# Gate pass of a graph network: segment sums from fp32 products with widened one-hots instead of three bf16 pieces

## The diff under test

The message is no longer split. GpSimd copies the fp8 one-hots of a step into an fp32 buffer (`hot_wide`, two slots in memory that the stage already holds), one group after each of its two gathers, where it made `rest` and `piece2` before. TensorE runs eight products per step, fp32 one-hot by fp32 message, in place of the 24 products of fp8 one-hot by bf16 piece. VectorE's half of `piece2` is gone. The fp8 one-hot buffer is free for its next load when the copy is done, no longer when the products are.

```diff
@@ -1877,7 +1877,7 @@
 
             steps = NG // 2
             s = {n: sem(f"gate_{n}") for n in (
-                "ids", "near", "z_low", "z", "abs", "exps", "log_f", "log_s", "soft_f", "soft_s", "sig", "m", "rest", "piece2", "piece2_v",
+                "ids", "near", "z_low", "z", "abs", "exps", "log_f", "log_s", "soft_f", "soft_s", "sig", "m", "hot_wide",
                 "acc_ps", "acc_first", "acc_added", "at")}
             far_ready = [sem(f"gate_far_ready{h}") for h in range(WA)]
             near_in = [sem(f"gate_near_in{h}") for h in range(WA)]
@@ -1888,7 +1888,6 @@
             e_rows = src_e32_t.rearrange("(p g) s -> p g s", p=P)
             BH, BA = banks[0:4], banks[4:6]
             log_f, log_s = (x_.rearrange("p (t f) -> p t f", f=D) for x_ in (banks[6][:], bank_bf[:].bitcast(F32)))
-            LOW = GT
 
             with ExitStack() as stack:
                 def tiles(name, shape, dt=F32, slots=2):
@@ -1908,15 +1907,13 @@
                 soft_f = stage[:].rearrange("p j f -> p (j f)")[:, 0:TILE].rearrange("p (t f) -> p t f", f=D)
                 sig = stage_t[:].rearrange("p j f -> p (j f)")[:, 0:TILE].rearrange("p (t f) -> p t f", f=D)
                 m = tiles("m", [P, 2 * GT, D], F32, WA)
-                rest = tiles("rest", [P, 2 * GT, D])
-                piece2 = tiles("piece2", [P, 2 * GT, D], BF16)
+                WIDE = WB8 * TILE // 2 + WA * OF
+                hot_wide = [state[:, WIDE + h * 2 * TILE:WIDE + (h + 1) * 2 * TILE].rearrange("p (t n) -> p t n", n=P)
+                            for h in range(2)]
                 block = stack.enter_context(nc.Block())
 
                 def by_group(x_):
                     return x_[:].bitcast(BF16).rearrange("p (g j) n -> p g (j n)", g=2)
-
-                def top(x_):
-                    return x_[:].bitcast(BF16)[:, :, 1:2 * D:2]
 
                 def half(x_, k):
                     return x_[:].rearrange("p g (j k f) -> p (g j) k f", k=2, f=D)[:, :, k, :]
@@ -1939,7 +1936,7 @@
                                              ).then_inc(near_of_in[h % WA], 16)
                         if p := part(0):
                             h, st, n, nth = p
-                            at_least(sp, s["acc_ps"], n - WB8)
+                            at_least(sp, s["hot_wide"], 2 * (n - WB8))
                             sp.dma_start(by_group(hot[h]), hots[:, bass.ds(2 * st, 2), :]).then_inc(hot_in[h], 16)
 
                     rolling(sp, steps, WB8, 0, tick)
@@ -1956,6 +1953,10 @@
                                 ap=ids[h // WA][:, 2 * (h % WA) + g:2 * (h % WA) + g + 1], axis=0),
                         ).then_inc(far_ready[h % WA], 16)
 
+                    def widen(h, g):
+                        pool.tensor_copy(hot_wide[h % 2][:, GT * g:GT * (g + 1), :],
+                                         hot[h][:, GT * g:GT * (g + 1), :]).then_inc(s["hot_wide"], 1)
+
                     def tick(part):
                         if p := part(0):
                             h, st, n, nth = p
@@ -1966,9 +1967,10 @@
                             gather(h, 0)
                         if p := part(5):
                             h, st, n, nth = p
-                            pool.wait_ge(s["m"], n)
+                            pool.wait_ge(hot_in[h], 16 * nth)
                             at_least(pool, s["acc_ps"], n - 2)
-                            pool.tensor_tensor(rest[h % 2][:], m[h % WA][:], top(m[h % WA]), ALU.subtract).then_inc(s["rest"], 1)
+                            pool.sem_inc(turn, 1)
+                            widen(h, 0)
                         if p := part(0):
                             h, st, n, nth = p
                             if h % WA == WA - 1 and not (isinstance(st, int) and st + 1 >= steps):
@@ -1976,10 +1978,7 @@
                             pool.sem_inc(turn, 1)
                             gather(h, 1)
                         if p := part(5):
-                            h, st, n, nth = p
-                            pool.wait_ge(s["rest"], n)
-                            pool.tensor_tensor(piece2[h % 2][:, LOW:, :], rest[h % 2][:, LOW:, :], top(rest[h % 2])[:, LOW:, :],
-                                               ALU.subtract).then_inc(s["piece2"], 1)
+                            widen(p[0], 1)
 
                     take_ids(0, 0)
                     rolling(pool, steps, WB8, 5, tick)
@@ -1989,18 +1988,14 @@
                     def tick(part):
                         if p := part(6):
                             h, st, n, nth = p
-                            pe.wait_ge(hot_in[h], 16 * nth)
-                            pe.wait_ge(s["piece2"], n)
-                            pe.wait_ge(s["piece2_v"], n)
+                            pe.wait_ge(s["hot_wide"], 2 * n)
+                            pe.wait_ge(s["m"], n)
                             at_least(pe, s["acc_added"], n - 2)
                             pe.sem_inc(s["at"], 1)
-                            rows = (top(m[h % WA]), top(rest[h % 2]), piece2[h % 2][:])
                             for g in range(2):
                                 for j in range(GT):
-                                    for q in range(3):
-                                        last = pe.matmul(BA[h % 2][:, g * D:(g + 1) * D], lhsT=hot[h][:, g * GT + j, :],
-                                                         rhs=rows[q][:, g * GT + j, :], start=(j == 0 and q == 0),
-                                                         stop=(j == GT - 1 and q == 2))
+                                    last = pe.matmul(BA[h % 2][:, g * D:(g + 1) * D], lhsT=hot_wide[h % 2][:, g * GT + j, :],
+                                                     rhs=m[h % WA][:, g * GT + j, :], start=j == 0, stop=j == GT - 1)
                             last.then_inc(s["acc_ps"], 1)
                         if p := part(1):
                             h, st, n, nth = p
@@ -2042,12 +2037,6 @@
                             dve.wait_ge(s["log_s"], n)
                             dve.scalar_tensor_tensor(out=log_s, in0=half(z[h % 2], 1), scalar=0.0, in1=log_s,
                                                      op0=ALU.max, op1=ALU.add).then_inc(s["soft_s"], 1)
-                        if p := part(5):
-                            h, st, n, nth = p
-                            dve.wait_ge(s["rest"], n)
-                            at_least(dve, s["acc_ps"], n - 2)
-                            dve.tensor_tensor(piece2[h % 2][:, 0:LOW, :], rest[h % 2][:, 0:LOW, :], top(rest[h % 2])[:, 0:LOW, :],
-                                              ALU.subtract).then_inc(s["piece2_v"], 1)
                         if p := part(2):
                             h, st, n, nth = p
                             dve.wait_ge(far_ready[h % WA], 32 * ring(h, nth))
```

## The computation

```python
z = jnp.concatenate([x_i, x_j, edge_attrs], axis=-1)
h = jax.nn.sigmoid(z @ W_f + b_f) * jax.nn.softplus(z @ W_s + b_s)
message = jax.ops.segment_sum(h, source, num_segments=node_attrs.shape[0])
```

## The kernel as it stood

| | before |
|---|---|
| time, median of 3 runs | 10783.39 us (10780.36 to 10785.44) |
| profiled execution, its own time | 10772.9 us |
| span in the trace | 10771.2 us |
| granted TensorE clock, mean over the span | 0.802 |
| PE, PEld busy over the span | 7447.5 us (69%), 6339.8 us (59%) |
| DVE, ACT, POOL busy over the span | 6626.7, 5804.0, 7519.5 us |
| `rest` of the gate pass, first and last start | 7862.6 and 8783.5 us |

### Profiler output for the unedited kernel

One profiled execution on the slowest core, in us unless ns is written; L12 is line 12 of the kernel. 1 busy time (PEld: TensorE's weight loads), 2 busy tenths in 40 slices (PEclk: granted clock), 3 DMA queues, 4 the chain that ended last, 5 costly groups with the idle time before them and its releaser, 6 DMA issues. The chain is left out here.

```text
span 10771.2 us, 370369 instructions
## 1 busy us (share of the span) xinstructions
PE 7447.5 (69%) x126133; PEld 6339.8 (59%) x126134; DVE 6626.7 (62%) x16043; ACT 5804.0 (54%) x15784; POOL 7519.5 (70%) x9327
## 2 busy tenths in 40 slices
PE   6666666646587777787777877776778856445666
PEld 5444444434476666676666866666766646445565
DVE  7444444456538888447775367764389983654686
ACT  2555555556439999448886288873279952001000
POOL 2777777777648888458886488881079955774786
PEclk8555555555599999899998999997999989557767
DMA  6222222279996666585554955557999959667887
GB/s 241 70 65 70 66 70 65 66 247 330 259 358 206 203 203 202 193 296 170 169 169 114 365 178 170 169 148 220 402 289 273 275 177 344 195 194 250 291 258 200
DMA packets 1309923, 2215.99 MB, mean 206 GB/s; under 512 B 301035, under 2 KB 756988, under 8 KB 1282814
## 3 DMA queue, kind: packets, MB, share of 16 engines
q1 hardware_dynamic: 979550, 1174.10, 34.5%
q0 software_dynamic: 217824, 515.78, 16.8%
q10 hardware_dynamic: 112320, 523.03, 12.1%
HBM read 1321.38 MB, written 845.82 MB: 201 GB/s over the span
## 5 line engine op out<-in xcount | busy, mean ns | idle before, releaser
L638 POOL DMA_INDIRECT by_src<-sort_rec,slots x1560 | 1543.0, 989 | 651.2 <-issue 651.2
L1311 POOL DMA_INDIRECT NEAR<-spread_f,gather_ids_l x1368 | 1324.4, 968 | 337.4 <-issue 252.3
L1386 ACT ACTIVATE z_l<-z_l,stat_l 128x64 f32<-128x64 f32 x5472 | 1438.2, 336 | 0.0
L772 PE MATMUL bank<-hots_t 104*128 104x512 bf16 (+3 forms) x1568 | 613.1, 466 | 722.7 <-ACT junk L597 722.6
L1474 PE MATMUL bank<-m_l,NEAR 128*128 128x64 bf16 x5472 | 556.6, 193 | 526.0 <-issue 398.9
L1474 PEld LDWEIGHTS bank<-m_l,NEAR 128*128 128x128 bf16 x5472 | 491.3, 97 | 570.4 <-issue 561.3
L772 PEld LDWEIGHTS bank<-hots_t 104*128 104x128 bf16 x1568 | 217.4, 139 | 1022.0 <-ACT junk L597 834.7
L1320 POOL TENSOR_TENSOR rest_l<-m_l 128x512 f32<-128x512 f32 x684 | 716.8, 1048 | 134.3 <-DVE m_l L1374 125.8
L1486 PE MATMUL bank<-wm_diag,zr_t_l 128*128 128x128 f32 x5472 | 804.1, 291 | 0.0
L1486 PEld LDWEIGHTS bank<-wm_diag,zr_t_l 128*128 128x128 f32 x5472 | 672.1, 193 | 155.8 <-issue 155.8
L1300 POOL TENSOR_TENSOR piece_l<-rest_l 128x512 bf16<-128x512 f32 x684 | 712.2, 1041 | 60.0 <-POOL rest_l L1320 12.2
(11 more groups left out here) (384 smaller groups left out, 26661.7 us busy)
## 6 DMA issues: line engine op xcount, KB each, us to landing
spread_f<-unit_rows_a ACTq DMA_DIRECT2D x342, 512.0 KB, 5.9
hot_t_l<-dst_hots_t SPq DMA_DIRECT2D x456, 256.0 KB
NEAR<-dst_hots SPq DMA_DIRECT2D x456, 256.0 KB, 3.2
unit_hot_a<-src_hots_t SPq DMA_DIRECT2D x342, 256.0 KB, 4.1
dst_hots<-NEAR SPq DMA_DIRECT2D x228, 256.0 KB, 2.4
dst_hots_t<-hot_t_l SPq DMA_DIRECT2D x228, 256.0 KB, 2.0
NEAR<-dst_hots_t SPq DMA_DIRECT2D x114, 512.0 KB, 12.2
spread_f<-sum_unit_rows ACTq DMA_DIRECT2D x114, 512.0 KB, 6.0
```

Source lines behind the costliest of these rows:

```text
L638: pool.indirect_dma_start(out=by_src, out_offset=bass.IndirectOffsetOnAxis(ap=slots[h][:, j:j + 1], axis=0), in_=rec[h][:, j, :], in_offse ...
L772: pe.matmul(to, lhsT=cols[:, t * P:width], rhs=cols[:, 0:width], start=True, stop=False, skip_group_check=True)
L1311: pool.indirect_dma_start(out=far_in[h % WA][:, g * GT:(g + 1) * GT, :].rearrange("p j f -> p (j f)"), out_offset=None, in_=spread_f, in_o ...
L1386: last = act.activation(z[h % WA][:, t, :], z[h % WA][:, t, :], ACT.Relu, scale=stat[h % WA][:, 2, t:t + 1])
```

## On the chip

About level: a run takes 0.46% more time than it did.

The changed kernel takes 10830.06 us (median of 8 runs, 10821.65 to 10835.96) against 10780.31 us of the kernel before in the same rounds: +49.75 us, a ratio of 1.0046 with a 95% interval of 1.0035 to 1.0057.

What follows compares the result with a forecast made beforehand. TensorE was to bound the gate pass at 3.37 + 1.84 - 0.79 = 4.42 us per step, likeliest 4.49 us; 228 x (4.49 - 4.07) = +96 us, nothing outside changing, gave 10879 us, range 10850 to 10920 us.

Steps and rivals of the forecast that it cites:

- TensorE would become the limit: Gate pass: TensorE goes to 4.42 us per step, more than the 4.07 us the step lasts, and bounds the pass.
- eight fp32 products would take 1.84 us: TensorE's segment sums: eight fp32 products of 64 columns cost 1.84 us per step, replacing 24 bf16 products at 0.79 us.
- the case named for the other side: Gate pass: products overlap, TensorE stays under 3.66 us, step falls to about 3.7 us, 84 us less; chance of faster 0.05.
- the step would be 4.49 us: Gate pass: TensorE, almost without gaps, sets a step of 4.42 to 4.55 us, likeliest 4.49 us, against 4.07 us.
- an allowance for gaps: TensorE in the gate pass: from 4.42 us of work to a likeliest step of 4.49 us, running almost without gaps.
- GpSimd would end at 3.23 to 4.09 us busy per step: GpSimd in the gate pass: loses 1.05 + 0.62 us, gains two widening copies of 1.24 to 2.10 us together.
- VectorE set the step before: Gate pass before the change: VectorE, busy 3.79 us of a 4.07 us step, sets it; TensorE waits for its ACC.
- VectorE would give back its 0.42 us per step: VectorE in the gate pass: without its half of piece2, busy time falls 0.42 us to 3.37 us per step.

## Review

### Why the direction was right and the size was wrong

The main cause of the measured slowdown is TensorE's segment sums. Eight fp32 products of 128 by 128 weights take 1.88 us per step where 24 bf16 products took 0.79 us. That lifts TensorE's work to 1.88 + 1.06 + 1.35 = 4.29 us, more than the 4.06 us that a step lasted, and TensorE is then busy for 910.00 of 910.00 us at full clock. 228 steps of 4.29 - 4.06 = 0.22 us (from unrounded starts) are 51 us; +49.75 us was measured.

- That TensorE would become the limit: right. With ten products instead of eight the step grew by the 0.44 us that the two took, and the time by about another 103 us; with four it fell to 17.5 us under the kernel before. With GpSimd's widening copies cut to a quarter the time did not change (ratio 1.0047 against 1.0046).
- That eight fp32 products would take 1.84 us, "no cheaper for their few columns": right. They took 1.88 us, and on half of the columns still 1.86 us, so they did not overlap so well that TensorE would have stayed under ScalarE's 3.66 us (the case named for the other side). Each appears as two records with a weight load each, one every 0.112 us, against 0.029 us for a bf16 product with an fp8 one-hot. The Trainium skill, TensorE: Matmul & The Clock Gate, in the section on weight-path perf modes, says that the fast weight load is used for 128 weights only if they are not fp32. By the rule in the LDWEIGHTS section of that page of the Trainium skill, 128 columns / 1.2 give 107 ns as an estimate for one load. The distance of 112 ns lies close to that, but the records of the fp32 loads are 0.19 us long and overlap, and no run here parts the load itself from a fixed cost of a record.
- That the step would be 4.49 us: wrong, and here is the step that failed: "TensorE therefore goes to 3.37 + 1.84 - 0.79 = 4.42 us per step". The 3.37 us is a busy time, taken from a kernel in which TensorE stood idle in each step. There the last block of a step, the one-hots by near rows, counts in full:

```profile
8304.87 1.51 PE L2023 MATMUL bank<-NEAR,gate_hot_t 128*128 128x128 bf16 x24
...
8307.06 0.19 PE L2001 MATMUL bank<-gate_m,NEAR 128*128 128x64 bf16 x1 [0.68 <-DVE ACC L2074]
```

It starts at 8304.87 us, and the idle time begins 1.51 us later, at 8307.06 - 0.68 = 8306.38 us. In the trace of the kernel after, the same block is written as 1.51 us long too, but the next starts after 1.35 us; the 0.16 us by which the record of its final product outlasts that start lie under the next block as soon as the engine does not stop. Added up from start to start, the kernel before has about 0.79 + 1.07 + 1.35 = 3.21 us of TensorE work, and with the fp32 products in place of the 0.79 us the sum comes to 4.26 us with the forecast 1.84 us, and to 4.30 us with the measured 1.88 us. That is 0.13 us of the error. The other 0.07 us was an allowance for gaps ("4.42 to 4.55 us, likeliest 4.49 us"): there are none. 228 x (4.49 - 4.29) = 46 us is the whole miss.
- That GpSimd would end at 3.23 to 4.09 us busy per step and have room: right but for the bound. It ended at 674.23 / 212 = 3.18 us; a copy of 512 elements per partition took 0.62 us, the lower price, and in those 910 us TensorE never waited for one.
- That VectorE set the step before: right. In 910 us of the pass it waited for other engines for only 6.1 us.
- That VectorE would give back its 0.42 us per step if TensorE let it (to about 3.7 us, 84 us less, in the case named for the other side): wrong. With four fp32 products in place of eight, or with the third piece taken out of the kernel before, the step only fell from 4.06 to 3.98 us and the time by 17.5 and 19.7 us. VectorE's part of the split had filled a wait between two dependent VectorE operations: from the start of the second softplus operation to the start of z it was 1.00 us in the mean with it and 0.90 us without it. VectorE still sets the step of 3.98 us, by its own order: with four products it waited for other engines for 3.2 us of 830. Whether that empty wait can be used otherwise stays open: VectorE's adds to ACC, moved there, did not fit into it and delayed z, and the kernel was about 58 us slower than with four products alone.

### What to carry to other kernels

Fewer products are not less work: price a product by the start-to-start distance of the same operand types and shape in the trace, per record. Eight fp32 products here took 1.86 us with 32 columns and 1.88 us with 64. When an engine that had gaps is to become the limit, add its work from start to next start; a busy time taken beside gaps holds a tail (0.16 us here) that vanishes. And before work is taken off an engine, look at what stood before it: an instruction that fills a wait for a result is worth the difference of the two start times, not its length.

### What the runs showed of the hardware that was not expected

- fp32 products of 32 and of 64 columns start almost equally far apart: sixteen records took 1.86 and 1.88 us at a granted clock of 1.00. Inside the block the records lie 0.112 us apart, with 0.205 us from the last to the next work, so a further product cost 0.22 us and not an eighth of the block.
- An instruction of 0.42 us on VectorE, in the wait between two dependent ones, put the second off by 0.10 us in the mean.
- GpSimd's copy from fp8 to fp32 took 0.617 us for 512 and 0.297 us for 128 elements per partition, which as an estimate from these two is (617 - 297) / 384 = 0.83 ns per element and a fixed 0.19 us; its subtraction of 512 fp32 elements took 1.05 us.
